# Moving the next batch's transpositions and the landmark products in TensorE's queue (two-layer attention kernel)

**Trace summary.** How to read it: one execution, slowest core, us unless ns; L and a number is a source line. 1 busy time by engine, 2 the same in 40 slices (tenths; PEclk the granted TensorE clock), 3 DMA queues, 4 the chain that set the end, 5 groups by cost and what they waited for, 6 DMA issues and landing times. The chain is left out here.

```text
span 1391.2 us, 25967 instructions
## 1 busy us (share of the span) xinstructions
PE 1259.6 (91%) x10305; PEld 586.2 (42%) x10305; DVE 1009.8 (73%) x1288; ACT 851.1 (61%) x1447; POOL 236.2 (17%) x309
## 2 busy tenths in 40 slices
PE   6968999999999999999999978888989899899980
PEld 4631222222222222222222235555788566678860
DVE  6878999899998999989999546765755588523324
ACT  3534888888878788788887845555211366534431
POOL 4201010000000000000000011100653222135550
PEclk9977999999999999999999989998999599999995
DMA  5763113223233231322311111100010111123316
GB/s 149 223 178 69 46 44 75 52 61 71 47 75 88 55 75 42 76 56 57 75 40 70 69 51 49 31 16 16 18 40 28 56 43 35 45 69 100 103 52 185
DMA packets 75204, 94.96 MB, mean 68 GB/s; under 512 B 13236, under 2 KB 44684, under 8 KB 74052
## 3 DMA queue, kind: packets, MB, share of 16 engines
q1 hardware_dynamic: 69996, 83.19, 23.3%
q0 software_dynamic: 5088, 10.12, 2.4%
HBM read 54.30 MB, written 38.56 MB: 67 GB/s over the span
## 5 line engine op out<-in xcount | busy, mean ns | idle before, releaser
L670 ACT ACTIVATE b_exp_ring<-psum 128x512 f32<-128x512 f32 x1024 | 555.6, 600 | 147.1 <-PE psum L725 143.9
L612 DVE TENSOR_REDUCE b_mx<-psum 128x2 f32<-128x1024 f32 x507 | 595.7, 1219 | 64.8 <-PE psum L557 63.7
L725 PE MATMUL psum<-b_q,b_k 75*128 75x512 bf16 x1024 | 311.8, 387 | 1.5 <-ACT b_exp_ring L670 1.5
L701 PE MATMUL psum<-b_exp_ring,b_v 128*32 128x512 f32 x2048 | 273.6, 606 | 0.9 <-ACT b_exp_ring L670 0.7
L725 PEld LDWEIGHTS psum<-b_q,b_k 75*128 75x128 bf16 x1024 | 79.2, 97 | 315.8 <-ACT b_exp_ring L670 222.0
L556 PE MATMUL psum<-b_k,b_q 64*128 64x512 bf16 x512 | 168.6, 395 | 25.4 <-DVE b_mx L612 10.6
L557 PE MATMUL psum<-b_ko,b_qo 64*128 64x512 bf16 x512 | 168.6, 395 | 0.0
L740 POOL CAST b_neg<-b_neg_rest 16x128 bf16<-16x128 f32 x32 | 8.9, 279 | 637.8 <-DVE b_neg_rest L623 637.8
L1834 ACT ACTIVATE e_hT<-psum,e_b 128x358 f32<-128x358 f32 (+3 forms) x96 | 53.4, 559 | 79.2 <-PE psum L1854 66.4
L556 PEld LDWEIGHTS psum<-b_k,b_q 64*128 64x128 bf16 x512 | 44.7, 93 | 128.2 <-DVE b_mx L612 41.4
L701 PEld LDWEIGHTS psum<-b_exp_ring,b_v 128*32 128x32 f32 x2048 | 41.2, 108 | 108.3 <-issue 106.5
(11 more groups left out here) (278 smaller groups left out, 1463.9 us busy)
## 6 DMA issues: line engine op xcount, KB each, us to landing
b_q<-q_ops SPq DMA_DIRECT2D x48, 192.0 KB
b_k<-k_ops SPq DMA_DIRECT2D x48, 192.0 KB
k_ops<-a_k SPq DMA_DIRECT2D x20, 256.0 KB, 3.3
x_disp<-b_zeros SPq DMA_DIRECT2D x13, 320.0 KB
e_x<-x_disp SPq DMA_DIRECT2D x8, 520.0 KB
v_ops<-a_vs SPq DMA_DIRECT2D x4, 1024.0 KB, 5.1
b_v<-v_ops SPq DMA_DIRECT2D x16, 256.0 KB
av_out<-b_acc SPq DMA_DIRECT2D x128, 32.0 KB, 1.7
```

The source lines that it names most:

```text
L612: nc.vector.reduce_max(mx[:, d % 2, :, i // 2, i % 2], pair, AX.X).then_inc(sem("b_max_done"), 1)
L670: act.activation(ex[:, n % E_RING, :], g.bank(5 + n % 3), ACT.Exp, scale=ATT_SCALE)\
L701: last = nc.tensor.matmul(AV[32 * i:32 * i + 32, :], v[s][:, at_v:at_v + 32], ex[:, (4 * group + i) % E_RING, :], start=(kb == 0), stop=(k ...
L725: nc.tensor.matmul(g.bank(5 + n % 3), k[s][0:XROWS, h, kb * P:(kb + 1) * P], q[s][0:XROWS, h, half * BANK:(half + 1) * BANK], start=True, ...
```

**Starting point.**

- median of 3 runs: 1393.2 us (1393.18 to 1394.06)
- profiled execution, own time: 1393.22 us
- its span: 1391.2 us
- busy, whole span: PE 1259.6 us (91%), DVE 1009.8 (73%), ACT 851.1 (61%), POOL 236.2 (17%)
- layer0_outputs, its N scores (L1157): first start 826.5, last start 965.3 us
- four DVE pieces of nv (L1031), second passage: start 898.77, 0.85 us in all
- k products (L145), second passage: start 899.55, 1.99 us
- first product for the landmark sums (L1138), second passage: start 901.38 us
- ACT copy of the last transposed exponents, last batch: start 971.70, 1.02 us; products with v start 972.77
- from the transpositions of the last couple's first exponents to the next k products: first passage 849.31 to 861.84, second 889.51 to 899.55

**Task.**

```python
x = x + s * g
xn = _layernorm(x, axis=-1)
...
qkv = x @ W_attn
q, k, v = jnp.split(qkv, 3, axis=-1)
...
q_l = _landmarks(q, nL)
k_l = _landmarks(k, nL)
L = jax.nn.softmax(jnp.einsum('bhtd,bhld->bhtl', q, k_l), axis=-1)
P = _iterative_inv(jax.nn.softmax(jnp.einsum('bhld,bhmd->bhlm', q_l, k_l), axis=-1))
N = jax.nn.softmax(jnp.einsum('bhld,bhtd->bhlt', q_l, k), axis=-1)
y = L @ (P @ (N @ v))
```

**Modification.** In TensorE's queue the landmark products come in front of the last of the eight groups of transposed exponents (they now wait for all exponents of the batch), and the next batch's rows are transposed in front of the products with v. What each instruction computes, and all other engines' queues, stay as they are.

```diff
--- before.py
+++ after.py
@@ -1183,6 +1183,14 @@
                                                    g.ident[:, :])
                     last.then_inc(sem("c_enT_ps"), 1)
 
+                def k_scores():
+                    pe.wait_ge(sem("c_en"), PAIRS * (b + 1))
+                    for r in range(2):
+                        for j in range(4):
+                            p = 2 * j + r
+                            last = nc.tensor.matmul(KPS[:, j, r, :], landmarks(p), kl[strip(p), :], start=True, stop=True)
+                    last.then_inc(sem("c_K_ps"), 1)
+
                 pe.wait_ge(sem("c_landmarks"), 3 * (b + 1))
                 pe.wait_ge(sem("c_kT"), b + 1)
                 pe.wait_ge(sem("c_qT"), b + 1)
@@ -1195,13 +1203,12 @@
                     transposed(c, 0)
                     if c + 1 < NC:
                         n_scores(c + 1)
+                    else:
+                        k_scores()
                     transposed(c, 1)
 
-                for r in range(2):
-                    for j in range(4):
-                        p = 2 * j + r
-                        last = nc.tensor.matmul(KPS[:, j, r, :], landmarks(p), kl[strip(p), :], start=True, stop=True)
-                last.then_inc(sem("c_K_ps"), 1)
+                if b + 1 < B:
+                    x_transposed(b + 1)
                 pe.wait_ge(sem("c_enT"), PAIRS * (b + 1))
                 for t in range(TB):
                     for j in range(4):
@@ -1209,8 +1216,6 @@
                                                 enT[:, t, 4 * LM * j:4 * LM * (j + 1)],
                                                 start=(t == 0), stop=(t == TB - 1))
                 last.then_inc(sem("c_nv"), 1)
-                if b + 1 < B:
-                    x_transposed(b + 1)
                 pe.wait_ge(sem("c_nvT"), b + 1)
                 for r in range(2):
                     last = nc.tensor.transpose(NVT(r), nvT[:, 2 * r:2 * r + 2, :].rearrange("p i n -> p (i n)"),
```

**Estimate beforehand.** No single engine was taken as the limit: TensorE's queue order was, VectorE's queue behind it. Passages of 1.7 + 1.7 + 0.7 made +4.1 us, raised to +4.8 for low clock: 1398.0 us, range 1395.3 to 1401.5.

**After the run.** The kernel now needs 0.69% more time.

With the change the kernel takes 1402.51 us (median of 10 runs, 1400.39 to 1406.78) against 1393.28 us (10 runs, 1391.17 to 1394.51): ratio 1.0069, 95% interval 1.0057 to 1.0082, slower by some 9 us. The profiled execution took 1402.77 us, its span is 1400.7 us against 1391.2. Over the span PE is busy 1263.6 us (90%), DVE 1008.6, ACT 851.1, POOL 236.4: TensorE has 4 us more; the other engines' busy times hardly changed (VectorE 1.2 less, GpSimd 0.2 more).

The account below looks back on a forecast made before the run.

Parts of the forecast that it names:

- the place: Three passages from one batch to the next, where TensorE's queue order is the limit; the last batch gains nothing.
- the wait: TensorE, free at about 892.7, waits for c_kx, which still ends at 894.98 in the second passage.
- Only the rows' move costs, the landmark products' move gains nothing: Landmark products run some 2 us earlier without advancing c_kx; the next rows' transposition stalls, +1.7 us a passage at full clock.
- a passage lengthens by 1.7 us at full clock: Second passage: sums products start near 903.05 instead of 901.38, since the rows' transposition waits for c_kx.
- The first passage costs only 0.7 us: First passage: clock already at 0.51 between 853.3 and 857.8, later finish of the products falls into full clock, +0.7 us.
- A new gap of over 2 us may lower the clock in a further passage: TensorE's new gap may cost a further passage low clock, about 2.5 us in the first; sum leaned from +4.1 to +4.8.
- The strongest other side: Early landmark products keep the first passage at full clock, winning 2.5 against 1.7: 1395.8 us, no change; within 0.2% had 0.14.

**Why the prediction was wrong.**

The prediction said slower, by 4.8 us to 1398.0 us with 1401.5 as the upper end; the kernel became 9 us slower, at 1402.5 us. The direction, the place and the wait were right; the size was half, because of the clock.

**The main cause of the outcome.** Moving the next rows' transposition ahead of the products with v makes TensorE wait 2.5 us, in each of three passages, for c_kx, VectorE's read of the landmark scores. VectorE finishes it no earlier than before, because it makes x_norm first and only then takes the maximum and the difference of those scores. That wait costs twice. By its length and the new order it costs 1.65 us a passage: with the stall filled by unused products, so that the clock stayed full, a passage took 13.52 us against the 11.87 of the second and third passage before, and the kernel 1397.6 us. (The three together are 2.5 us slower and not 5, since the first passage before had itself a low clock and took 14.35 us.) Behind the idle stretch TensorE's granted clock fell from 1.00 to 0.50, from 2.4 to 1.2 GHz, so that the products with v took 5.3 us instead of 3.66 in the second passage. In the profiled executions that is 6.1 us over the three passages (46.7 us against 40.6 with the stall filled); between the medians it is 4.9 us (1402.5 against 1397.6). The traced execution with the stall filled was one of that kernel's shortest, 1394.8 us, which makes the first figure the larger. Everything behind the waiting transposition in TensorE's queue waited with it: the last piece that the products with v need, ScalarE's copy of the exponents, was there at 895.26, but they began at 897.68, behind the rows. The Trainium skill, "Trainium Architecture — The Big Picture", section "What this means for kernel authors", says that work on one engine doesn't hold up another unless a semaphore ties them. The trace agrees: 2.48 us of idle TensorE, ended by the semaphore of c_kx.

Point by point:

- *Only the rows' move costs, the landmark products' move gains nothing.* Right. With the landmark products alone moved the kernel took 1392.75 us (ratio 0.9994, interval across 1), with the rows alone moved 1403.4 us, as slow as with both. In that kernel TensorE idled 1.9 us and not 2.5, since the landmark products took up part of the stretch, but the rows' transposition was released by c_kx at the same distance from the passage's start (5.6 us in both).
- *TensorE stalls on c_kx until VectorE is through with x_norm and c_kx, and a passage lengthens by 1.7 us at full clock.* Right, 1.65 measured with the stall filled. The products with v start 2.4 us later in the passage, and 0.7 us of that come back by the first sums product: behind the products with v the rows' transposition (0.9) and the wait for ScalarE's copy of the rows (0.9) fall away, and a wait for c_nvT and one for VectorE's sum (0.55 each) come in. When VectorE read the landmark scores before it made x_norm, the stall fell to 1.34 us and the passage at full clock to 12.41 us (+0.54), which shows that VectorE's order sets the stall's end.
- *The first passage costs only 0.7 us, as its low clock ends before the later products do.* Wrong, it cost 1.97. The prediction kept the low stretch where it had been (853.3 to 857.8). It moved: the last transposition of exponents ran at full clock (1.10 us, where it had taken 1.97), and the clock was at 0.50 behind the stall instead, up to 860.2, over the rows' transposition (1.94) and about half the products with v (5.56 in all). That the last transposition kept its clock need not be the landmark products' doing: it also took 1.09 us with the rows alone moved, where the landmark products stood behind it.
- *A new gap of over 2 us may lower the clock in a further passage; 0.7 us were added for it.* This is the step that failed. The clock fell in all three passages of the profiled execution. In the second, the products with v took 1.68 us more for it (5.34 against 3.66), the other half of the passage's 3.33. The prediction had the sign and the price of one fall (2.5 us in the first passage before) and counted it as a chance. In the profiled execution the low clock took 2.8 us in the first passage (16.32 against 13.54 with the stall filled), 1.7 in the second and 1.6 in the third, 6.1 in all. The first passage before had already lost 2.5 to it, so 3.6 us were new, where the prediction had 0.7 for a further fall and took 1.0 off in the first passage.
- *The strongest other side, that early landmark products keep the first passage's clock full.* With those products alone moved the first passage did take 11.87 us instead of 14.35; but the second had a low clock (13.56), and the time didn't change. Nor is it shown that those products keep the clock full: with only the rows moved, or only the wait added, the first passage was also at full clock up to the stall, without them. In the full change the clock fell behind the stall all the same.

The trace of the kernel before had an idle stretch of this length, and the prediction didn't use it. Ahead of the last batch's first exponents TensorE waits 2.55 us for ScalarE, and the next three groups run at half clock:

```profile
947.73 1.97 PE L1182 MATMUL psum<-ident,c_en 128*128 128x128 f32 x8 [2.55 <-ACT c_en L1104]
949.63 3.78 PE L1157 MATMUL psum<-c_kT,c_qlm 32*128 32x512 f32 x8
953.35 1.97 PE L1182 MATMUL psum<-ident,c_en 128*128 128x128 f32 x8
```

At full clock the same groups take 1.09 and 1.99 us; the granted clock from 947.7 to 955.1 was 0.50. The same 2.55 us, with 3.78 us for the scores behind them, stand in the traces of all six other kernels here. A fall in each new passage was thus the likelier case.

That the idle stretch lowers the clock, and not the new order of transpositions and products, is tested from both sides. With the new order and the stretch filled, the clock stayed at 1.00 in three passages of three. With the old order and only a wait for c_kx added (1.9 us idle), the kernel took 1400.7 us, 7.6 more than before, where the wait by its length makes 4.1 at most, and the clock was low in two passages of three. The Trainium skill, "TensorE: Matmul & The Clock Gate", section "A second HAM failure mode: psum-queue depth-cycling", describes a kernel in which short idles of TensorE between groups of matmuls are enough to send the clock back and forth between its two levels. The traces here agree: idle stretches of 1.1 to 2.5 us, products with v at 3.66 us or at 4.75 to 6.49.

What stays open: which passage loses its clock. Over the profiled executions of these kernels, idle TensorE of 2.5 us ahead of the rows' transposition was followed by low clock in three passages of three; 1.9 us, ahead of that transposition or of the products with v, in five of six; 1.1 to 1.3 us in two of six, and in the last batch 1.1 us in none of four; in the kernel before, where the longest stretches are 1.40 and 0.95 us in the first passage and 0.95 in the others, in one of three; 0.2 us, with the stretch filled, in none of three. Each kernel was traced once, so the counts show a trend and no rule. Of the span's growth, 0.8 us in the stretches between the passages and a net 0.1 us outside this function were not followed up.

**What to carry to other kernels.**

Before moving work up in an in-order queue to hide a copy behind it, look for every semaphore it waits on, and find in the timeline when that one really fires: here the copy's 0.9 us of waiting was bought with 2.5 us on another engine's result. Price a new idle stretch of TensorE twice, its length and the same matmuls at half clock behind it (1.6 to 2.8 us a passage here). Put the second into the sum, not into the range, if the kernel's own trace shows a low clock behind a gap of that length, as it did here behind 2.55 us, or behind a shorter one. If the order must stay, shorten the stall first: reading the landmark scores before the norm's last step gave back 6.6 us of the 9.2 that the change had cost.

**What the runs showed of the hardware that was not expected.**

- The clock fell behind TensorE idle stretches of 1.1 to 2.5 us, and behind equal stretches it fell in one passage and not in another: 1.11 us of idle time was followed by 3.66 us for the 64 products in one passage and by 5.35 in the next; 1.88 us by 3.66, and 1.87 us by 5.24.
- What follows an idle stretch can cost more than the stretch: behind 1.89 us the products with v took 6.49 us in place of 3.66, 2.8 us more.
- Unused products in a stall cost no time here: the rows' transposition still started 5.61 us into the passage, and 4.9 us came back between the medians.
- Equal idle time doesn't fix when the clock falls: behind the 2.55 us ahead of the last batch's first exponents, the eight transpositions took 1.97 us in six kernels and 1.10 in the one in which VectorE reads the landmark scores first; the scores behind them took 3.78 us in all seven.
